# Cross-attention stage: the shift is split on GpSimd, the turned outputs are copied by ScalarE and normalised once a sequence, and the expert loads move four groups back

## What was changed

Five things move in the first stage. GpSimd, not VectorE, splits the shift of each group, as a copy and a subtraction, and does so at its own place in its program: behind all that it did ahead of its loop over groups. ScalarE copies the turned outputs of each group out of the bank into `o_all`, and VectorE normalises all 16 heads of a sequence at once (new unit "D"). ScalarE, not VectorE, copies the second turn ("W", 0). Of the two DMAs of shift rows one is issued by ScalarE and one by SyncE. The four loads of expert weights, issued in groups 0 to 3, are issued in groups 4 to 7. GpSimd's program ahead of its loop is as it was. The lines that begin with @@ name the engine's program.

```diff
-SHIFT_AT, LEAD, VALUES_AFTER = 0.5, 4, 0.6
+SHIFT_AT, LEAD, VALUES_AFTER, NORM_AFTER = 0.5, 4, 0.6, 2.7
...
         if g % NQ == NQ - 1:
+            events.append((step_at[(g + 1) * KT + 3] + (NORM_AFTER if g + 1 < NGRP else 0.8), ("D", g // NQ, 0)))
...
-        rden = [s.sb(f"rden{i}", [P, TB, QH]) for i in range(2)]
+        o_all = s.sb("o_all", [P, TB, H1, HD1 + 1])
+        rden = s.sb("rden", [P, TB * H1])
...
+        def place_shift(eng, g, i):
+
+            (b, h0), at = heads_of(g), HALF * i + SHIFT_ROW
+            eng.dma_start(q4[b][at:at + 2, h0 // 2:h0 // 2 + QP, :].bitcast(F32),
+                          shift_rows[g % 2][QH * i:QH * i + QH, :].bitcast(F32)).then_inc(shift_in[g % 2], 16)
...
             for g in range(NGRP):
-                b, h0 = heads_of(g)
                 sp.wait_ge(shift_done, g + 1)
-                for i in range(2):
-                    at = HALF * i + SHIFT_ROW
-                    sp.dma_start(q4[b][at:at + 2, h0 // 2:h0 // 2 + QP, :].bitcast(F32),
-                                 shift_rows[g % 2][QH * i:QH * i + QH, :].bitcast(F32)).then_inc(shift_in[g % 2], 16)
+                place_shift(sp, g, 0)
...
         def _(pool):
+            def split_shift(g):
+
+                high, low = shift_parts[g % 2][:, :, :, 0, :], shift_parts[g % 2][:, :, :, 1, :]
+                both = shift[g % 2][:].rearrange("p t (i q) -> p t i q", i=2)
+                pool.wait_ge(shift_neg, g + 1)
+                if g >= 2:
+                    pool.wait_ge(shift_done, g - 1)
+                pool.tensor_copy(high, both).then_inc(shift_split, 1)
+                pool.wait_ge(shift_split, 2 * g + 1)
+                pool.tensor_tensor(low, both, high.bitcast(F32), ALU.subtract).then_inc(shift_split, 1)
+
...
+            def load(g):
+                pool.wait_ge(shift_in[g % 2], SHIFT_ROWS_IN * (g // 2 + 1))
+                k.load_experts(pool, g - 4)
+
             for g in range(NGRP - 2):
+                split_shift(g)
                 pool.wait_ge(shift_done, g + 1)
...
-                if g < 4:
-                    pool.wait_ge(shift_in[g % 2], SHIFT_ROWS_IN * (g // 2 + 1))
-                    k.load_experts(pool, g)
+                if g >= 4:
+                    load(g)
+            for g in range(NGRP - 2, NGRP):
+                split_shift(g)
+                load(g)
...
@@ tensor engine: the second turn waits for one normalisation a sequence
                 elif what == "W" and c == 0:
-                    pe.wait_ge(o_normed, NQ * (n + 1))
+                    pe.wait_ge(o_normed, n + 1)
...
@@ scalar engine
                     act.copy(shift_rows[n % 2][:], banks[bank][0:2 * QH, 0:S]).then_inc(shift_done, 1)
+                    act.wait_ge(shift_done, n + 1)
+                    place_shift(act, n, 1)
+                elif what == "N":
+                    b, h0 = heads_of(n)
+                    if b:
+                        act.wait_ge(o_normed, b)
+                    act.copy(o_all[:, :, h0:h0 + QH, :],
+                             banks[bank][:, 0:S].rearrange("p (t j r) -> p t j r", t=TB, j=QH)[:, :, :, 0:HD1 + 1]).then_inc(o_copied, 1)
+                elif what == "W" and c == 0:
+                    if n:
+                        act.wait_ge(y_done, n)
+                    act.copy(o_cols[:], banks[bank][:, 0:S]).then_inc(ocols_done, 1)
...
@@ vector engine
-                        if n >= 2:
-                            dve.wait_ge(shift_done, n - 1)
-                        dve.wait_ge(shift_neg, n + 1)
-                        high, low = shift_parts[n % 2][:, :, :, 0, :], shift_parts[n % 2][:, :, :, 1, :]
-                        both = shift[n % 2][:].rearrange("p t (i q) -> p t i q", i=2)
-                        dve.tensor_reduce(high.rearrange("p t i q -> p t q i"), maxima[n % 2][:].rearrange("p t (q i) m -> p t q i m", i=2),
-                                          X, ALU.max, negate=True).then_inc(shift_split, 1)
-                        dve.wait_ge(shift_split, 2 * n + 1)
-                        dve.tensor_tensor(low, both, high.bitcast(F32), ALU.subtract).then_inc(shift_split, 1)
-                elif what == "N":
-                    h0 = heads_of(n)[1]
-                    o = src[:, 0:S].rearrange("p (t j r) -> p t j r", t=TB, j=QH)
-                    if n >= NQ:
-                        dve.wait_ge(ocols_done, n // NQ)
-                    dve.reciprocal(rden[n % 2][:], o[:, :, :, HD1]).then_inc(rden_done, 1)
+                elif what == "D":
+                    rows = o_all[:].rearrange("p t h d -> p (t h) d")
+                    dve.wait_ge(o_copied, NQ * (n + 1))
+                    dve.reciprocal(rden[:], rows[:, :, HD1]).then_inc(rden_done, 1)
+                    if n:
+                        dve.wait_ge(ocols_done, n)
                     dve.wait_ge(rden_done, n + 1)
-                    for t in range(TB):
-                        ins = dve.tensor_tensor(o_rows[:, t, h0 * HD1:(h0 + QH) * HD1].rearrange("p (j d) -> p j d", j=QH),
-                                                o[:, t, :, 0:HD1], rden[n % 2][:, t, :].unsqueeze(2).broadcast_to([P, QH, HD1]), ALU.mult)
-                    ins.then_inc(o_normed, 1)
-                elif what == "W" and c == 0:
-                    dve.tensor_copy(o_cols[:], src[:, 0:S]).then_inc(ocols_done, 1)
+                    dve.tensor_tensor(o_rows[:].rearrange("p t (h d) -> p (t h) d", d=HD1), rows[:, :, 0:HD1],
+                                      rden[:].unsqueeze(2).broadcast_to([P, TB * H1, HD1]), ALU.mult).then_inc(o_normed, 1)
```

More of the change, by code:

```diff
@@ L499, in stage_one @@
         score_full, probs_done, pv_done = sem("score_full"), sem("probs_done"), sem("pv_done")
-        o_full, o_out, rden_done, o_normed, ocols_done, y_done = map(sem, ("o_full", "o_out", "rden_done", "o_normed", "ocols_done", "y_done"))
+        o_full, o_out, o_copied, rden_done, o_normed, ocols_done, y_done = map(
+            sem, ("o_full", "o_out", "o_copied", "rden_done", "o_normed", "ocols_done", "y_done"))
         max_full, max_done, shift_neg, shift_split, shift_done = map(sem, ("max_full", "max_done", "shift_neg", "shift_split", "shift_done"))
@@ L517, in reader @@
                     "T": (ctxT_done, KCH * n + c + 1), "K": (klo_done, KCH * n + c + 1), "V": (v9_done, KCH * n + c + 1),
-                    "M": (max_done, 2 * (UNITS_PER_GROUP * n + c) + i + 1), "F": (shift_done, n + 1), "N": (o_normed, n + 1),
+                    "M": (max_done, 2 * (UNITS_PER_GROUP * n + c) + i + 1), "F": (shift_done, n + 1), "N": (o_copied, n + 1),
                     "W": ((ocols_done, y_done)[c % 2], n + 1)}[what]
@@ L532, in walk @@
             for i, u in enumerate(stream):
-                if u[0] in ("scores", "values"):
+                if u[0] in ("scores", "values", "D"):
                     yield u, use, None
@@ L783, in _ @@
                     continue
-                if before:
+                if before and u[0] != "D":
                     for i in range(2):
@@ L787, in _ @@
                     before = None
+                if u[0] == "D":
+                    continue
                 if u[0] == "M":
@@ L814, in unit @@
                     return
-                if what in "TKVHGQF":
+                if what in "TKVHGQFN" or (what, c) == ("W", 0):
                     act.wait_ge(spare_full, use + 1)
@@ L859, in heads_out @@
                 if g >= 2:
-                    act.wait_ge(o_normed, g - 1)
+                    act.wait_ge(o_copied, g - 1)
                 act.copy(oT[g % 2][:], o_ps[:, 0:S]).then_inc(o_out, 1)
@@ L869, in _ @@
                     heads_out(NGRP - 1)
-                elif u[0] != "values":
+                elif u[0] not in ("values", "D"):
                     unit(u, use, bank)
@@ L879, in unit @@
                 what, n, c = u
-                src = banks[bank]
-                if what in "NW":
+                src = None if bank is None else banks[bank]
+                if (what, c) == ("W", 1):
                     dve.wait_ge(spare_full, use + 1)
@@ L914, in unit @@
                         dve.wait_ge(max_done, 2 * UNITS_PER_GROUP * (n + 1))
+                        if n >= 2:
+                            dve.wait_ge(shift_split, 2 * (n - 1))
                         dve.tensor_reduce(shift[n % 2][:].rearrange("p t (i q) -> p t q i", i=2), maxima[n % 2][:].rearrange("p t (q i) m -> p t q i m", i=2),
                                           X, ALU.max, negate=True).then_inc(shift_neg, 1)
-                        if n >= 2:
-                            dve.wait_ge(shift_done, n - 1)
@@ L925, in unit @@
-                        dve.tensor_tensor(low, both, high.bitcast(F32), ALU.subtract).then_inc(shift_split, 1)
-                elif what == "N":
-                    h0 = heads_of(n)[1]
-                    o = src[:, 0:S].rearrange("p (t j r) -> p t j r", t=TB, j=QH)
-                    if n >= NQ:
-                        dve.wait_ge(ocols_done, n // NQ)
```

(15 more changed lines are left out.)

## The program it belongs to

```python
def _L0_xattn_ref(x, y, wq, bq, wk, bk, wv, bv, wo, bo):
    # x: [2, 256, 128] a core, y: [2, 1601, 96] a core, 16 heads of 8
    q = (x @ wq + bq).reshape(B, Sq, H, D).transpose(0, 2, 1, 3)
    k = (y @ wk + bk).reshape(B, -1, H, D).transpose(0, 2, 1, 3)
    v = (y @ wv + bv).reshape(B, -1, H, D).transpose(0, 2, 1, 3)
    scores = jnp.einsum('bhqd,bhkd->bhqk', q, k) / jnp.sqrt(jnp.asarray(D, x.dtype))
    attn = jax.nn.softmax(scores, axis=-1)
    out = jnp.einsum('bhqk,bhkd->bhqd', attn, v)
    return out.transpose(0, 2, 1, 3).reshape(B, Sq, E) @ wo + bo
```

## The kernel as it stood

| | |
|---|---|
| time, median of 3 runs | 449.49 us (448.98 to 451.54) |
| the profiled execution: time, span of its slowest core | 450.16 us, 448.3 us |
| spans of the 8 cores | 440.4 to 448.3 us |
| mean granted TensorE clock of the cores | 0.954 (the slowest core) to 0.981 |
| busy share of the slowest core: PE, DVE, ACT, POOL | 91%, 69%, 58%, 30% |
| PE, DVE, ACT busy in 80 to 100 us | 19.37, 18.56, 15.54 us |
| first turn of a shift (group 0), end of the first stage | 41.91 us, 202.2 us |
| DVE in a group: the two instructions of the split | 189 and 168 ns |
| DVE in a group: reciprocal, two multiplications | 201 ns, 2 x 185 ns |
| ACT: copy of 128 x 256, exponential of 128 x 1024 | 368 ns, 1025 ns |
| issue of one DMA of shift rows on SP | 634 ns |

### Profiler output for the unedited kernel

One profiled execution on the slowest core, in us unless ns is written; L12 is line 12 of the kernel. 1 busy time (PEld: TensorE's weight loads), 2 busy tenths in 40 slices (PEclk: granted clock), 3 DMA queues, 4 the chain that ended last, 5 costly groups with the idle time before them and its releaser, 6 DMA issues. The chain is left out here.

```text
span 448.3 us, 8797 instructions; the slowest of 8 cores (440.4 to 448.3 us)
## 1 busy us (share of the span) xinstructions
PE 410.0 (91%) x3260; PEld 290.9 (65%) x3260; DVE 310.1 (69%) x712; ACT 262.2 (58%) x488; POOL 134.8 (30%) x192
## 2 busy tenths in 40 slices
PE   8999999999799999976999997999979998879995
PEld 8446455454445554335788886799757987658984
DVE  5467678998779997005655765677988565998544
ACT  3555677777567787953535532455557752489532
POOL 4549836427031100005200001100756201973010
PEclk9999999999879999985899998699969999999999
DMA  4322655234330300006860000000000000000000
GB/s 106 103 47 65 95 75 127 53 98 95 62 74 7 71 2 2 2 1 170 221 177 1 1 1 1 1 0 2 2 0 1 0 2 2 0 1 0 3 1 23
DMA packets 19163, 19.01 MB, mean 42 GB/s; under 512 B 11159, under 2 KB 16328, under 8 KB 19122
## 3 DMA queue, kind: packets, MB, share of 16 engines
q1 hardware_dynamic: 15410, 12.06, 10.4%
q0 software_dynamic: 3712, 6.41, 8.0%
HBM read 11.84 MB, written 0.79 MB: 28 GB/s over the span
## 5 line engine op out<-in xcount | busy, mean ns | idle before, releaser
L912 DVE TENSOR_REDUCE a1m_maxima<-a1m_side 128x1 f32<-128x512 f32 (+1 forms) x208 | 126.4, 665 | 23.2 <-PE a1m_side L680 22.6
L854 ACT ACTIVATE a1m_probs<-a1m_score 128x1024 f32<-128x1024 f32 (+1 forms) x104 | 106.3, 1025 | 32.5 <-PE a1m_score L743 31.9
L680 PE MATMUL a1m_side<-a_k,a_q 64*128 64x512 f32 (+1 forms) x256 | 76.0, 413 | 2.7 <-DMA a_k<-a_k_lo 2.6
L743 PE MATMUL a1m_score<-a_q,a_k 64*128 64x256 f32 (+1 forms) x416 | 74.3, 313 | 0.9 <-DMA a_q<-a1m_shift_rows 0.6
L680 PEld LDWEIGHTS a1m_side<-a_k,a_q 64*128 64x128 f32 x256 | 39.4, 187 | 45.0 <-issue 21.1
L774 PE MATMUL a1m_o<-a1m_probs,a_v 128*9 128x256 f32 (+1 forms) x832 | 65.6, 387 | 2.8 <-ACT a1m_oT L861 1.5
L743 PEld LDWEIGHTS a1m_score<-a_q,a_k 64*128 64x128 f32 (+1 forms) x416 | 47.3, 185 | 8.9 <-issue 7.1
L2033 ACT ACTIVATE arena<-e_score,e_bias_s,e_inverse_s 128x128 f32<-128x128 f32 (+1 forms) x64 | 30.1, 491 | 6.8 <-DVE e_bias_s L2175 6.7
L341 POOL DMA_DIRECT2D a_k<-a_k_hi x28 | 14.4, 520 | 60.6 <-ACT a1m_shift_rows L829 55.2
L1748 POOL TENSOR_TENSOR e_inverse_s<-e_norms_s,t_minus_half 128x8 f32<-128x8 f32 x16 | 26.6, 1669 | 14.6 <-DVE e_norms_s L2151 14.1
L1743 POOL TENSOR_TENSOR e_rstd_s<-e_var_s,t_minus_half 128x2 f32<-128x2 f32 x8 | 5.6, 700 | 80.0 <-DVE e_var_s L2065 79.8
(11 more groups left out here) (318 smaller groups left out, 874.9 us busy)
## 6 DMA issues: line engine op xcount, KB each, us to landing
arena<-in_L_ffn_W_dram POOLq DMA_DIRECT2D x16, 128.0 KB, 4.5
m_wqkv<-in_L_ffn_wqkv_dram SPq DMA_DIRECT2D x2, 768.0 KB
a_k<-a_k_hi SPq DMA_DIRECT2D x28, 50.0 KB
a_k<-a_k_hi POOLq DMA_DIRECT2D x28, 50.0 KB, 2.5
a_k<-a_k_lo POOLq DMA_DIRECT2D x28, 50.0 KB, 3.5
a_k<-a_k_lo SPq DMA_DIRECT2D x28, 50.0 KB
m_w<-in_L_ffn_W_dram SPq DMA_DIRECT2D x1, 1364.0 KB, 9.1
a_ctx<-in_ctx_dram SPq DMA_DIRECT2D x2, 576.0 KB
```

The costliest lines, as they stand in the source:

```text
L680: mm = pe.matmul(side[bank][:, j * width:(j + 1) * width], q4[b][rows, h0 // 2 + p, qt * P:(qt + 1) * P], k4[n % SLOTS][rows, p, at:at + w ...
L743: return pe.matmul(score_ps[step % 2][0:n, cols], k4[g % SLOTS][rows, p, t * P:t * P + n], q4[b][rows, h0 // 2 + p, :], start=True, stop=True)
L854: act.activation(probs[step % NPB][0:n, :], score_ps[step % 2][0:n, :], ACT.Exp, scale=float(HD1) ** -0.5).then_inc(probs_done, 1)
L912: dve.tensor_reduce(to, from_, X, ALU.max).then_inc(max_done, 1)
```

## Expected

The prediction took TensorE to set the first stage's pace, busy 19.37 of 20 us. Losses of +5.0, +1.5, +1.0 and +0.5 against gains of -2.0 and -1.5 summed to +4.5 us: 454.0 us, in 449.5 to 459.5.

## On the chip

The kernel now needs 2.0% more time.

| | before | after |
|---|---|---|
| time, median | 449.24 us | 457.77 us |
| ratio of the times, 95% interval | | 1.0205 (1.017 to 1.024) |
| the profiled execution: spans of the 8 cores | 440.4 to 448.3 us | 451.6 to 455.1 us |
| mean granted clock of the cores | 0.954 to 0.981 | 0.944 to 0.955 |

The changed kernel is 2.05% slower, some 8.5 us; the interval leaves no doubt that it is slower, but spans 2%. In some runs the cores of one die run at a lower clock and longer: the ratios here leave such runs out, while the medians in microseconds are of all runs, so that small differences between medians are not to be read.

What follows compares the result with a forecast made beforehand.

Steps and rivals of the forecast that it cites:

- The late first split: Turn of group 0: TensorE waits for GpSimd's split behind its buffer clears and starts near 46.9 us, +5.0 us.
- The clock behind it: After TensorE's new gap at the turn of group 0: a lower granted clock may cost +1.5 us.
- The DMA waits: First stage: later expert loads free DMA queues where TensorE waited 2.3 us for keys, 0.6 for shift rows; -2.0 us taken.
- VectorE's relief: First stage: VectorE loses about 0.36 us of splitting and 0.57 of normalising a group; -1.5 us over the stage.
- ScalarE behind the last maxima and the longer end of the stage: First stage: ScalarE's added copy and issue cost +1.0 us behind the last maxima; the longer stage end +0.5.
- Slower splits in the later groups against half an issue saved: Later groups: GpSimd splits some 0.5 us slower than VectorE, against half a DMA issue saved; 0.
- The other side: First stage: VectorE really paces the groups, -6.5 us, and DMA waits go, -2.9, against +5.0: 445 us; faster 0.10.

## Looking back

### Why the prediction was right, and which of its terms were mis-sized

The shift of a group is the negative of its maxima; it is split into two parts, which TensorE must turn before it goes on (the turn of the group). The main cause of the slower time is that GpSimd splits the first shift only behind its buffer clears: TensorE waits 5.0 us for it and then runs at half clock for some 17 us, together about +10.9 us in the median of the eight cores, against 2.1 us gained in the later groups and 0.9 us lost at the stage's end. With the first split alone given back to VectorE the kernel took 447.4 us against 457.8 for the change and 449.1 for the kernel before.

- **The late first split, +5.0 us: right.** The prediction read from the timeline that VectorE had the split done at 40.91 us while GpSimd cleared buffers until 46.00, and that TensorE would start the turn near 46.9. The slowest core started it at 47.04, behind an idle time of 4.96 us. That the time of the turn fits so closely is in part luck: the clears ended at 46.47 us there, 0.47 later than in the trace before, and the split took 0.46 us in place of the 0.8 put down. It is the place in GpSimd's order and not the engine: with all splits on GpSimd but three clears behind the first, the turn came at 41.9 us in the median, on no core behind a wait for the split, and the kernel took 449.2 us (0.9995, 0.9956 to 1.0033).
- **The clock behind it, +1.5 us: the mis-sized step.** That the gap may cost clock was named, but its price was put at a quarter of what it was. After the idle stretch the granted clock was 0.50 through 50 to 60 us, and core 0 came back to 1.00 only near 64 us, having worked with two short waits of 0.35 us until 56 us and without one from there; from the turn of group 0 to that of group 1 it took 28.9 us in place of 23.1, so +5.8 us. With 22 dummy matmuls in the wait the turn was as late, the clock stayed at 1.00 and the kernel took 452.0 us: 5.8 us of the loss are the clock's (5.5 by the ratios), and the 5.0 us of waiting stay. The prediction went by two rows. The one of 200 to 210 us shows the half clock beside idle time, TensorE being busy 5.00 of 10 us, and not behind it as was said; read further, that clock stayed at 0.50 until 216 us, with TensorE busy without a break from 210 us, so that 16 us at half clock stood in the trace. The other, 0.83 around a wait of 2.3 us, is some 7 us at half clock, and that core took 20.0 us for the group where the others took 18.5 to 18.8: a price of some 1.2 us, and what followed a wait twice as long was nearly five times that. The two levels are 2.4 and 1.2 GHz; that an idle TensorE falls to the lower one and steady work brings it back is what the Trainium skill says ("TensorE: Matmul & The Clock Gate", Part 1: The HAM clock gate). By that rule, the trace agrees: 1.00 before the gap, 0.50 behind it, and 1.00 again where the gap was filled.
- **The DMA waits, -2.0 us, and VectorE's relief, -1.5 us: too much for the median core, and partly for the wrong reason.** The later groups gained 2.1 us in all, from the turn of group 1 to that of group 7. The slowest core, from whose rows the terms were taken, gained more than they say: 112.8 us before, 108.2 to 108.5 on every core after. The wait for keys, 1.0 to 2.3 us on seven of the eight cores before, did go, but the later expert loads were not the main reason: with the first split on VectorE, the kernel took 447.8 us with the loads in groups 0 to 3 and 447.4 with the loads in groups 4 to 7, though one core of eight had the wait again in full. The split taken off VectorE is not the reason either: with the split alone moved, those groups took 110.1 us against 110.3. What is left, the shift rows issued by two engines and the copies and the normalisation taken off VectorE, was not separated.
- **ScalarE behind the last maxima and the longer end of the stage, +1.5 us: near.** From the turn of group 7 to stage two it took 0.9 us more.
- **Slower splits in the later groups against half an issue saved, 0.** TensorE waited 1.6 us in seven groups for GpSimd's split, 0.4 us at the longest, and the groups did not become longer by it: the split moved alone left them at 110.1 us.
- **The other side, 445 us by VectorE's relief coming back whole.** This held that VectorE sets the pace of the groups. Its lighter groups did not come back whole: the six groups from the turn of group 1 to that of group 7 became shorter by only 2.1 us together in the median, the vanished DMA waits included. TensorE was busy 19.4 of 20 us in 80 to 100 us before and after. With the first split left on VectorE, all the rest of the change took only 0.5% off the time (ratio 0.9947, 0.9899 to 0.9994).

The forecast was 454.0 us and the time 457.8: the direction and the largest cause were right. The clock term alone was 4.3 us short. That the rest then seems to fit is in part luck: the median core lost 10.1 us, and the time grew by only 8.5; in the profiled executions the slowest core had lost more in the later groups before the change than the others had, so the change gave it more back.

### What to carry to other kernels

Before work is moved to an engine with idle time, look at what that engine does at the moment when the work is first wanted: GpSimd was 30% busy over the span and 100% busy in the 5 us that counted. Price a gap of some microseconds in TensorE twice, as the gap and as the half clock that may follow it, and look in the same trace for the longest stretch at half clock before the second is put low. If the gap can't be avoided, dummy matmuls that end before it does can give back the second price: here 22 of them gave back 5.8 us, while 38, which outlasted the gap by 3 us, gave back 2.0.

### What the runs showed of the hardware

- A gap of 5.0 us in TensorE cost 5.8 us more behind it, in the median of the eight cores (5.7 to 6.5 us on each), with the granted clock at 0.50 for some 17 us. Before the change, a wait of 2.3 us on one core was followed by some 7 us at 0.50 (0.83 in 120 to 140 us), a wait of 1.5 us on another by less (0.91), and waits of 1.0 to 1.5 us on five cores by none (1.00).
- The dummy matmuls of 128 x 128 in fp32 took 0.225 us each, against the 0.12 expected.
- On operands of 128 x 8 GpSimd was hardly slower than VectorE: 190 and 200 ns for its copy and subtraction against 189 and 168 ns for VectorE's reduction and subtraction, where 0.4 us each had been assumed.
- The issue of a DMA of shift rows took as long on ScalarE's queue as on SyncE's, 0.62 and 0.64 us in the median of the eight. Only the first was longer on ScalarE's queue, 1.22 us on this core and up to 1.49 on others; why was not looked into:

```profile
48.05 0.66 SPq L570 DMA_DIRECT2D a_q<-a1m_shift_rows  x1
48.05 1.22 ACTq L570 DMA_DIRECT2D a_q<-a1m_shift_rows  x1
```
